# Edge network of a graph kernel: GpSimd writes 160 unread columns after each gather of source rows

## What was changed

After each of the four gathers of a group GpSimd writes zeros to a tile `pause` of 128x160 float32 that nothing reads. Each write adds one to the semaphore `paused` and waits first until all writes before it are done. The gathers themselves, their indices, targets and waits stay the same and stand in the loop of the step now. A helper `wait_past(eng, sem, value)` is `wait_ge`, left out where the value is a constant of 0 or less.

```diff
+PAUSE = 160
...
+            pause = sb("pause", [P, PAUSE], F32, life)
...
+                paused = sem("paused", ctx)
...
                         wait_past(pool, z1_made, q - (UNROLL - 1))
                         pool.sem_inc(pool_turns, 1)
-                        gather(pool, p_got[s % UNROLL], half_of(idx[s // 2], s), gathered[s])
+                        rows = half_of(idx[s // 2], s)
+                        for j in range(GROUP):
+                            pool.indirect_dma_start(p_got[s % UNROLL][:, j, :], None, p_tab,
+                                                    bass.IndirectOffsetOnAxis(rows[:, j:j + 1], 0)).then_inc(gathered[s], 16)
+                            wait_past(pool, paused, q * GROUP + j)
+                            pool.sem_inc(pool_turns, 1)
+                            pool.memset(pause[:, :], 0.0).then_inc(paused, 1)
```

## The computation

```python
h = relu(layernorm(x))
x = x + relu(segment_sum(norm[:, None] * h[dst], src) @ W.T + b)   # first layer
h = relu(layernorm(x))
edge = concat([h[src], h[dst], edge_attr_16], axis=-1)             # second layer: 400,000 x 112
m = relu(edge @ W1 + b1)                                           # 112 -> 128
m = relu(m @ W2 + b2)                                              # 128 -> 128
m = m @ W3 + b3                                                    # 128 -> 48
update = segment_sum(m, dst) / max(count, 1)
x = x + h + update
```

## The kernel as it stood

| | |
|---|---|
| time, median of 3 | 6589.37 us |
| the profiled execution, its own time | 6589.7 us |
| its span | 6587.9 us |
| granted TensorE clock, mean | 0.912 |
| TensorE busy | 5640.8 us (86%) |
| VectorE busy | 3407.9 us (52%) |
| GpSimd busy | 3296.1 us (50%) |
| ScalarE busy | 1872.6 us (28%) |

### One profiled run, no edit

How to read it: one execution, slowest core, us unless ns; L and a number is a source line. 1 busy time by engine, 2 the same in 40 slices (tenths; PEclk the granted TensorE clock), 3 DMA queues, 4 the chain that set the end, 5 groups by cost and what they waited for, 6 DMA issues and landing times. The chain is left out here.

```text
span 6587.9 us, 157908 instructions
## 1 busy us (share of the span) xinstructions
PE 5640.8 (86%) x45852; PEld 4587.8 (70%) x45853; DVE 3407.9 (52%) x8786; ACT 1872.6 (28%) x3672; POOL 3296.1 (50%) x3414
## 2 busy tenths in 40 slices
PE   3886999999999887888888888888888888888888
PEld 3873888888888775666666666666666666666667
DVE  9999999999999653333323232322322323323223
ACT  1226555555555222111111111111111111111111
POOL 1001000000001124777777777777777777777776
PEclk9999999999999966998889998899988998888887
DMA  6005777777777633333333333333333333333333
GB/s 155 11 0 182 268 266 270 268 267 270 268 268 269 224 111 98 85 83 85 83 83 85 83 84 83 83 84 83 83 84 84 84 84 83 85 83 83 85 83 61
DMA packets 506752, 852.99 MB, mean 129 GB/s; under 512 B 277228, under 2 KB 306126, under 8 KB 506278
## 3 DMA queue, kind: packets, MB, share of 16 engines
q1 hardware_dynamic: 401687, 640.85, 31.2%
q0 software_dynamic: 104960, 210.78, 13.0%
HBM read 579.37 MB, written 271.78 MB: 129 GB/s over the span
## 5 line engine op out<-in xcount | busy, mean ns | idle before, releaser
L1360 POOL DMA_INDIRECT p_got<-p_tab,idx_d x3136 | 2986.0, 952 | 961.5 <-issue 871.1
L1350 DVE TENSOR_TENSOR h<-z,nb 128x512 f32<-128x512 f32 x784 | 542.3, 692 | 1800.6 <-PE z L1332 1798.6
L1346 ACT ACTIVATE h<-z,b_col 128x512 f32<-128x512 f32 x784 | 539.4, 688 | 3266.9 <-PE z L1493 3266.9
L1326 PEld LDWEIGHTS z<-ident_f,p_got 128*128 128x128 f32 x3136 | 403.0, 158 | 1263.6 <-DMA p_got<-p_tab,idx_d 1107.0
L816 PE MATMUL a_ps<-tile_r,pair_l 128*128 128x288 bf16 x6272 | 1210.1, 288 | 84.2 <-DVE tile_r L870 74.4
L870 DVE TENSOR_SCALAR tile_r<-iota_r,key_r,dst_i 128x576 bf16<-128x576 f16 x3136 | 1174.6, 433 | 139.2 <-PE a_ps L816 113.5
L837 PE MATMUL out_ps<-gw,a_got 121*128 121x144 bf16 x13716 | 1237.3, 225 | 9.8 <-DVE big L884 6.1
L796 ACT CAST stage<-a_ps 128x576 uint16<-128x576 f32 x1568 | 1000.9, 639 | 731.0 <-PE a_ps L816 707.8
L1326 PE MATMUL z<-ident_f,p_got 128*128 128x128 f32 x3136 | 578.1, 314 | 649.1 <-DMA p_got<-p_tab,idx_d 646.7
L837 PEld LDWEIGHTS out_ps<-gw,a_got 121*128 121x128 fp8e4 x13716 | 1000.6, 97 | 129.0 <-issue 24.3
L1332 PEld LDWEIGHTS z<-w_sb,h 128*128 128x128 f32 x6272 | 981.2, 223 | 50.6
(11 more groups left out here) (169 smaller groups left out, 3316.7 us busy)
## 6 DMA issues: line engine op xcount, KB each, us to landing
a_got<-a_tab SPq DMA_DIRECT2D x396, 576.0 KB
a_tab<-stage SPq DMA_DIRECT2D x392, 576.0 KB, 3.1
rel<-rel_row SPq DMA_DIRECT2D x392, 192.0 KB
p_got<-p_tab,idx_d POOLq DMA_INDIRECT x3136
ef<-in_edge_t SPq DMA_DIRECT2D x392, 64.0 KB
q_win<-q_tab SPq DMA_DIRECT2D x784, 24.0 KB
a_tab<-big SPq DMA_DIRECT2D x22, 567.0 KB
q_tab<-q_out SPq DMA_DIRECT2D x14, 672.0 KB, 4.7
```

The lines of the kernel that those rows point to most:

```text
L1326: pe.matmul(out_tile, p_rows[:, j, :], ident_f[:, :], start=False, stop=False, is_transpose=True, skip_group_check=True)
L1346: return act.activation(h1[:, :], z1[:, :], ACT.Relu, bias=b1_col[:, 0:1])
L1350: return dve.tensor_tensor(h2[:, :, :], z2[:, :, :], nb2[:, :].unsqueeze(1).to_broadcast([P, GROUP, H]), ALU.max)
L1360: pool.indirect_dma_start(p_rows[:, j, :], None, p_tab, bass.IndirectOffsetOnAxis(idx[:, j:j + 1], 0)).then_inc(landed, 16)
```

## Measured

Change in run time: +6.5%.

The kernel takes 7016.29 us (median of 8 runs, 7013.85 to 7016.9) against 6588.44 us before (8 runs, 6583.01 to 6591.6): ratio 1.065, 95% interval 1.0638 to 1.0661. It is 428 us slower; the forecast was 811 us.

A forecast was written before the change was run, and what follows sets the result against it. GpSimd's gathers were taken to pace the edge network, the kernel's last 4,000 us. Adding 0.25 us to each of 3,136 steps gives 784 us, so 6,589 becomes about 7,375, leaned to 7,400 us; range 7,100 to 8,800 us.

The forecast's parts named there:

- two other writes: GpSimd's earlier writes of 128x1024 (0.951 us) and 128x128 (0.20 us), giving about 0.23 us for 160 columns.
- TensorE's clock: Edge network: it should not decide, since gathers farther apart give TensorE more slack in each group.
- the next gather, I expect, still needs its 0.30 us after it: GpSimd, edge network: the gap stays whole behind each write, so every step grows by 0.25 us.
- the sum of 784 us: Edge network: 3,136 gather steps, each longer by 0.25 us, taking 6,589 to about 7,375 us.
- The semaphore chain costs nothing: GpSimd, between gathers: waiting for the previous write is free, as that write ended a gather ago.
- 25 us for longer gathers: Edge network: lean from about 7,375 to 7,400 us for gathers that come out of another instruction.
- The strongest way to the other side: GpSimd gap: 0.30 us is start-up hiding the 0.25 us write; about 6,590 us (within 0.2%: chance 0.13).
- The dearer variant: GpSimd: a 0.74 us gap behind every write, each step 0.69 us longer, 8,750 us in all.

## Looking back

### Why the prediction missed its range

**What held.** The forecast was slower, with one reason: GpSimd's step from gather to gather sets the time of the edge network, so whatever lengthens that step goes into the end. The write of 160 columns was priced at 0.23 us from two other writes and took 0.250 us. It was expected 0.02 us after the gather, from a copy behind the last gather of an earlier stage, and starts at its recorded end; the two small errors cancel. TensorE's clock did not decide: its granted mean fell from 0.912 to 0.888, and to 0.855 with writes of 320 columns, whose extra 409 us the GpSimd rows still add up to (407 us).

**The step that failed: "the next gather, I expect, still needs its 0.30 us after it".** Behind a write of 160 columns it comes after 0.165 us. The gap of 0.30 us between two gathers has two parts: 0.165 us that stay behind a write however long it is (160 and 320 columns alike), and about 0.135 us that a write may fill. So a write of d costs about d - 0.135 us, not d. The number that shows it: with writes of one column, each 0.12 us long, the median step stayed at 1.249 us although the writes add 378.0 us of work; with 160 columns it is 1.361, with 320 columns 1.495 us. Per gather the sum was 0.25 us and the steady step grew by 0.112 us, which is 351 us instead of 784 us. That takes 433 us from the sum of 784 us. The stalls (50 us) and longer single gathers (27 us, both below), which were not in it, give 77 us back, and 428 us are left. In the trace the idle time ahead of the gathers, which was taken to stay, shrank by 389.8 us.

**The main cause of the 428 us** is the part of the write that lasts longer than about 0.135 us: 3,136 times 0.112 = 351 us. With the write left out and its waits and counts kept, the kernel took 6591.95 us, ratio 1.0004 to the kernel before.

**"The semaphore chain costs nothing" was wrong too.** It costs 50 us. With eight tiles in turn and a wait for the write eight before, the kernel took 6966.62 us instead of 7016.29 us, and the 35 stalls of 1.57 us were gone. The argument that the awaited write had ended a gather ago looked at the engine only. The sequencer, which hands the engine its instructions, comes to the wait earlier: it passes it 0.034 us after the awaited write ends, and so is never more than about one gather ahead. 35 times, once every 88 writes, it falls silent for 2.73 us, and the engine runs dry. It does so with the loose wait too, equally long and at the same writes, but there it is 8.1 us ahead and the engine has work. So the chain does not make the pauses; it exposes them. What the pauses are is open; they come every 88 gathers and the loop holds 32, so they do not go with its branch. The Trainium skill, page "Runtime: NRT & Kernel Launch", section "Instruction fetch mechanics", says that the sequencer streams its instructions in blocks while it executes. Such a fetch would fit pauses at even distances, but no run here separated it from other causes.

The rest, 428 - 351 - 50 = 27 us, is in the main single gathers that last longer than usual: 372 of them took over 1.00 us, against 126 before, and all that gathers last beyond their median adds up to 51 us, against 26 us before. Why was not tested. The forecast had added 25 us for longer gathers; their whole busy time did grow, by 44.0 us, but no row had given that size, and with one column it grew by only 2.6 us.

**The strongest way to the other side** had been a write that fits inside the 0.30 us. Its mechanism was right and only its size too large: about 0.135 us fit, not 0.30. The fault of the forecast was to hold "hidden whole" against "paid whole", with nothing between. Its own sum with 0.135 us hidden gives 3,136 times 0.115 = 361 us, about 6,950 us, already under the range of 7,100 to 8,800 us; stalls and longer gathers bring it to 7016 us.

**A reading to put right.** The forecast said that none of the gathers' idle time was put down to a missing buffer. The trace of the kernel before puts 84.4 us of it, in 277 waits, down to the matmul that completes `z`, which frees the buffer. But these gaps are the usual 0.30 us (84.4 / 277), so no time was lost to the buffer and the argument stands.

**The dearer variant**, a gap of 0.74 us behind every write, never came back: behind 3,100 writes the gap was 0.165 us in the median. The one row that it rested on was the first gather of the kernel, and says nothing of steady steps.

A reading of the gap that was at hand: the Trainium skill, page "Perfetto Trace Analysis", section "DMA Instruction — SWDGE (GPSIMD)", states that the recorded end of such a gather is when the last descriptor is written, and that its start is not recorded. In the section "GPSIMD Engine Instruction" it advises timing by the spacing of starts. The rows here do give each gather a start, 0.944 us before its end in the median, and by the rows this text goes. On the spacing the runs agree: one column moves the recorded edges (0.30 us of gap become 0.11 of write and 0.19 of gap) and leaves the spacing at 1.249 us.

### What to carry to other kernels

The idle time between two instructions of one engine need not be a cost that every neighbour pays again: part of it may be the tail or the start-up of one of them, which another instruction can fill. Here a write of 0.118 us between two gathers left the steady step as it was, one of 0.143 us made it 0.006 us longer, and one of 0.245 us cost 0.112 us. A size sweep with one near-zero point shows it at once; price by start-to-start spacing, not by adding durations and gaps. When writes or similar work are put between gathers, let their semaphore wait lag several instructions behind, so that the sequencer can stay ahead: here that was worth 50 us.

### What the runs showed of the hardware that was not expected

- Behind a gather, GpSimd's next gather came 0.30 us after its recorded end, its next write at once; behind a write the gather came 0.165 us (160 and 320 columns), 0.171 us (24) or 0.19 us (1 column) later. The steady step was 1.249 us with 0 and 1 column, 1.255 with 24, 1.361 with 160, 1.495 with 320.
- Writes of zeros on 128 partitions lasted 0.118, 0.143, 0.245 and 0.379 us in the median for 1, 24, 160 and 320 float32 columns.
- With a write between all gathers and a wait for the one before, 35 stalls came, one every 88 gathers, at 1, 160 and 320 columns alike (1.75, 1.57 and 1.48 us each). With the wait eight writes behind there were none.
- GpSimd's sequencer fell silent for 2.73 us 35 times, every 88 writes, in every kernel with writes, also where no stall of the engine came of it.
